# Two batched products in plain float32 instead of three products of rounded parts

### Which function is being tuned?

```python
def L0(x, mask, ...):
    h = relu(bn(conv1d(xT, conv1_w)))                 # 1 tap
    x_conv = relu(bn(conv1d(h, conv2_w, pad=8)) + xT) # 17 taps
    s = x @ w_se.T + b_se
    dist = sq[:, :, None] + sq[:, None, :] - 2.0 * einsum('bnd,bmd->bnm', s, s)
    A = exp(-dist) * mask                             # mask is adj
    msg = relu(x @ w_msg.T + b_msg)
    x_nmp = einsum('bnm,bmd->bnd', A, msg)            # product with the masked attention
    gi, gh = concat(x_conv, x_nmp) @ w_ih.T + b_ih, x @ w_hh.T + b_hh
    ...                                               # r, z, n as in a GRU cell
    return (1.0 - z) * n + z * x
def L1(x, adj, eps, W1, b1, W2, b2):
    aggregated = einsum('bnm,bmd->bnd', adj, x)       # product with the adjacency
    h = relu(((1.0 + eps) * x + aggregated) @ W1 + b1)
    return h @ W2 + b2
x = layernorm(x + L0(x, adj, ...))
x = layernorm(x + L1(x, adj, ...))
```

### Which lines change?

The product of the masked attention and the message, and the aggregation over the adjacency, take their operands in plain float32, one matmul in place of three. The six tiles with the parts are gone, with the operations that wrote them: ScalarE's `msg_hi` becomes the Relu that writes `msg`, its `x1_hi`, `adjT_hi` and `amask_hi` are dropped, so are VectorE's `msg_lo`, `x1_lo` and `amask_lo` and GpSimd's `adjT_lo`. `adjT` has two buffers in turn, which takes the place of the wait for `adjT_lo`. Columns and banks of the products are as they were.

```diff
-        adjT = sb("adjT", [P, BP, 512])
-        adjT_hi = sb("adjT_hi", [P, BP, 512], F32R)
-        adjT_lo = sb("adjT_lo", [P, BP, 512], F32R)
+        adjT = [sb(f"adjT{k}", [P, BP, 512]) for k in range(2)]
...
-            def adjT_second(n):
-
-                pool.wait_ge(adjT_hi_ready, n)
-                pool.tensor_tensor(adjT_lo[:], adjT[:], adjT_hi[:].bitcast(F32), ALU.subtract)\
-                    .then_inc(adjT_lo_ready, 1)
...
                 ins.then_inc(x1_ready, 1)
-                act.wait_ge(x1_ready, n)
-                act.activation(x1_hi[:, ts], x1[:, ts], ACT.Copy).then_inc(x1_hi_ready, 1)
-
-            def adjT_first(n):
-
-                act.wait_ge(adjT_ready, n)
-                act.activation(adjT_hi[:], adjT[:], ACT.Copy).then_inc(adjT_hi_ready, 1)
...
-                    act.activation(msg_hi[:], msg_pre[:], ACT.Relu).then_inc(msg_hi_ready, 1)
+                    act.activation(msg[:], msg_pre[:], ACT.Relu).then_inc(msg_ready, 1)
...
-                if following:
-                    act.wait_ge(masked, i + 2)
-                    act.activation(amask_hi[:], amask[:], ACT.Copy).then_inc(amask_hi_ready, 1)
...
-                    dve.wait_ge(msg_hi_ready, i + 1)
-                    dve.scalar_tensor_tensor(msg_lo[:], msg_pre[:], 0.0, msg_hi[:].bitcast(F32), ALU.max,
-                                             ALU.subtract).then_inc(msg_ready, 1)
-
                     dve.wait_ge(adj_turned, i + 1)
-                    dve.tensor_tensor(amask[:], ps[:, DA:DB + 1, :], expd[:], ALU.mult).then_inc(masked, 1)
-                if previous and following:
-                    x1_second(i)
-                if current:
-
-                    if previous:
-                        dve.wait_ge(adjT_lo_ready, i)
-                    dve.tensor_tensor(adjT[:], ps[:, DA:DB + 1, :],
+                    dve.tensor_tensor(amask[:], ps[:, DA:DB + 1, :], expd[:], ALU.mult).then_inc(amask_ready, 1)
+                    dve.tensor_tensor(adjT[b][:], ps[:, DA:DB + 1, :],
                                       diag[:].rearrange("c b q p m -> c b (q p m)"), ALU.add)\
                         .then_inc(adjT_ready, 1)
 
-                    dve.wait_ge(amask_hi_ready, i + 1)
-                    dve.tensor_tensor(amask_lo[:], amask[:], amask_hi[:].bitcast(F32), ALU.subtract)\
-                        .then_inc(amask_ready, 1)
...
-            x1_second(PAIRS, HALVES[0])
             ln2_residual(PAIRS - 1)
-            x1_second(PAIRS + 1, HALVES[1])
...
-            def batch_products(piece, bank, stationary_hi, stationary_lo, moving_hi, moving_lo):
+            def batch_products(piece, bank, stationary, moving):
 
                 for k in range(piece[0], piece[0] + piece[1]):
                     for q in range(2):
-                        dst, cols = ps[:, bank, k * N:(k + 1) * N], slice(q * N, (q + 1) * N)
-                        hi, lo = stationary_hi[:, 2 * k + q, :], stationary_lo[:, 2 * k + q, :]
-                        pe.matmul(dst, hi, moving_hi[:, k, cols], start=(q == 0), stop=False)
-                        pe.matmul(dst, hi, moving_lo[:, k, cols], start=False, stop=False)
-                        ins = pe.matmul(dst, lo, moving_hi[:, k, cols], start=False, stop=(q == 1))
+                        ins = pe.matmul(ps[:, bank, k * N:(k + 1) * N], stationary[:, 2 * k + q, :],
+                                        moving[:, k, q * N:(q + 1) * N], start=(q == 0), stop=(q == 1))
                 return ins
 
-            def aggregate(n, piece=WHOLE):
-
-                pe.wait_ge(x1_lo_ready, n)
-                pe.wait_ge(adjT_lo_ready, n if piece == WHOLE else PAIRS)
-                batch_products(piece, bank_of(piece, CA, (CA, CB)), x1_hi, x1_lo, adjT_hi, adjT_lo)\
-                    .then_inc(agg_done, 1)
+            def aggregate(n, b, piece=WHOLE):
+
+                pe.wait_ge(x1_ready, n)
+                pe.wait_ge(adjT_ready, n if piece == WHOLE else PAIRS)
+                batch_products(piece, bank_of(piece, CA, (CA, CB)), x1, adjT[b]).then_inc(agg_done, 1)
...
-                    batch_products(WHOLE, GNI, msg_hi, msg_lo, amask_hi, amask_lo).then_inc(xn_done, 1)
+                    batch_products(WHOLE, GNI, msg, amask).then_inc(xn_done, 1)
```

More of the change, by code:

```diff
@@ L128, in build_program @@
         msg_pre = sb("msg_pre", [P, TILES, D])
-        msg_hi = sb("msg_hi", [P, TILES, D], F32R)
-        msg_lo = sb("msg_lo", [P, TILES, D], F32R)
+        msg = sb("msg", [P, TILES, D])
         s_nat = sb("s_nat", [P, TILES, 3])
@@ L137, in build_program @@
         amask = sb("amask", [P, BP, 512])
-        amask_hi = sb("amask_hi", [P, BP, 512], F32R)
-        amask_lo = sb("amask_lo", [P, BP, 512], F32R)
-        adjT = sb("adjT", [P, BP, 512])
-        adjT_hi = sb("adjT_hi", [P, BP, 512], F32R)
-        adjT_lo = sb("adjT_lo", [P, BP, 512], F32R)
+        adjT = [sb(f"adjT{k}", [P, BP, 512]) for k in range(2)]
         x_shifted = sb("x_shifted", [P, T])
@@ L167, in build_program @@
         x1 = sb("x1", [P, TILES, D])
-        x1_hi = sb("x1_hi", [P, TILES, D], F32R)
-        x1_lo = sb("x1_lo", [P, TILES, D], F32R)
         x1b = sb("x1b", [P, TILES, D])
@@ L244, in build_program @@
         z_tanh = sem("z_tanh")
[L245 to L248, removed]
         n_ready = sem("n_ready")
@@ L275, in build_program @@
         msg_ready = sem("msg_ready")
-        x1_lo_ready = sem("x1_lo_ready")
-        masked = sem("masked")
         amask_ready = sem("amask_ready")
@@ L303, in build_program @@
         ln1_shift = sem("ln1_shift")
-        adjT_lo_ready = sem("adjT_lo_ready")
         x1b_ready = sem("x1b_ready")
@@ L482, in iteration @@
                 if current and following:
-                    adjT_second(i + 1)
                     pool.wait_ge(n_ready, i + 1)
@@ L506, in _ @@
             iteration(PAIRS - 1, 1, True, True, False)
-            adjT_second(PAIRS)
             for k in range(BP):
@@ L536, in ln1_apply @@
             def ln1_apply(n, piece=WHOLE):
-                bank, ts = bank_of(piece, GR, (GR, GNH)), tiles_of(piece)
+                bank = bank_of(piece, GR, (GR, GNH))
                 act.wait_ge(ln1_shift, n)
@@ L611, in iteration @@
                     agg_hi(i)
-                    adjT_first(i + 1)
                 if previous and following:
@@ L616, in iteration @@
                     copy_x(i, b)
-                if current and following:
-                    adjT_first(i + 1)
                 if early:
@@ L738, in ln1_statistics @@
                             ln1_sums, ln1_terms, ln1_var)
[L740 to L745, removed]
             def agg_lo(n, piece=WHOLE):
@@ L790, in iteration @@
                 if current:
-                    dve.wait_ge(msg_hi_ready, i + 1)
-                    dve.scalar_tensor_tensor(msg_lo[:], msg_pre[:], 0.0, msg_hi[:].bitcast(F32), ALU.max,
-                                             ALU.subtract).then_inc(msg_ready, 1)
                     dve.wait_ge(adj_turned, i + 1)
-                    dve.tensor_tensor(amask[:], ps[:, DA:DB + 1, :], expd[:], ALU.mult).then_inc(masked, 1)
-                if previous and following:
-                    x1_second(i)
-                if current:
-                    if previous:
-                        dve.wait_ge(adjT_lo_ready, i)
-                    dve.tensor_tensor(adjT[:], ps[:, DA:DB + 1, :],
+                    dve.tensor_tensor(amask[:], ps[:, DA:DB + 1, :], expd[:], ALU.mult).then_inc(amask_ready, 1)
+                    dve.tensor_tensor(adjT[b][:], ps[:, DA:DB + 1, :],
                                       diag[:].rearrange("c b q p m -> c b (q p m)"), ALU.add)\
                         .then_inc(adjT_ready, 1)
-                    dve.wait_ge(amask_hi_ready, i + 1)
-                    dve.tensor_tensor(amask_lo[:], amask[:], amask_hi[:].bitcast(F32), ALU.subtract)\
-                        .then_inc(amask_ready, 1)
                 if previous and following:
                     agg_lo(i)
-                elif previous:
-                    x1_second(i)
                 if current:
@@ L1147, in iteration @@
                 if previous and following:
-                    aggregate(i)
+                    aggregate(i, 1 - b)
                 if current:
@@ L1224, in _ @@
             for k in range(BP):
-                aggregate(PAIRS + k, HALVES[k])
+                aggregate(PAIRS + k, 1, HALVES[k])
             for k in range(BP):
```

### Where does the old version spend its time?

The page is one execution under the profiler, slowest core; times in us unless marked ns, Lnnn a source line. Parts: engine busy times, 40 slices in busy tenths (PEclk is TensorE's granted clock), DMA queues, the critical chain, the costliest instruction groups (busy, mean ns, idle before and its releaser), DMA issues.

```text
span 468.9 us, 8240 instructions
## 1 busy us (share of the span) xinstructions
PE 441.0 (94%) x3019; PEld 401.1 (86%) x3019; DVE 354.4 (76%) x796; ACT 255.5 (54%) x447; POOL 195.4 (42%) x364
## 2 busy tenths in 40 slices
PE   3799899999999999999999999999999999999954
PEld 2698889899898989999898999989899998989843
DVE  1678669688786879778686978778797887869674
ACT  2435553746556464655646474664637366564543
POOL 4303525253452625354262436336252634526332
PEclk9899999999999999999999999999999999999997
DMA  6310010301102020200202010020202002010001
GB/s 165 115 46 24 23 47 1 91 0 41 49 0 89 0 89 0 64 26 0 89 0 89 0 67 22 13 76 0 89 0 77 13 26 64 0 67 1 24 0 45
DMA packets 17168, 19.15 MB, mean 41 GB/s; under 512 B 3299, under 2 KB 12902, under 8 KB 17030
## 3 DMA queue, kind: packets, MB, share of 16 engines
q1 hardware_dynamic: 16310, 17.77, 12.0%
q10 hardware_dynamic: 720, 1.12, 0.8%
q0 software_dynamic: 128, 0.13, 0.3%
HBM read 14.82 MB, written 4.19 MB: 41 GB/s over the span
## 4 chain that ended last, share of the span: by engine, by line
PE 59%; DVE 20%; POOL 12%; ACT 4%; DMA 2%; issue 2%; SPq 1%; DVEq 0%; POOLq 0%
PE ps L982 12%; PE ps L983 11%; PE ps L984 11%; DVE hs L867 4%; DVE r L852 4%; PE ps L1140 3%; PE ps L1043 3%; PE ps L1045 3%; PE ps L1044 3%; DVE u L854 3%; POOL lr L435 2%; DVE w L858 2%; PE ps L1128 2%; ACT r_t L627 2%; PE ps L1114 2%; DMA bn<-in_L_gnn_bn_m_dram 2%
## 5 line engine op out<-in xcount | busy, mean ns | idle before, releaser
L982 PE MATMUL ps<-hs_hi,w_hi 128*128 128x256 f32 x416 | 124.6, 300 | 0.9 <-DVE msg_pre L881 0.9
L984 PE MATMUL ps<-hs_hi,w_lo 128*128 128x256 f32 x416 | 117.9, 283 | 0.0
L983 PE MATMUL ps<-hs_lo,w_hi 128*128 128x256 f32 x416 | 117.7, 283 | 0.0
L467 POOL TENSOR_TENSOR adjT_lo<-adjT,adjT_hi 128x1024 fp32r<-128x1024 f32 x16 | 38.7, 2420 | 142.2 <-ACT adjT_hi L550 142.2
L982 PEld LDWEIGHTS ps<-hs_hi,w_hi 128*128 128x128 f32 x416 | 78.8, 190 | 4.8 <-DVE hs_lo L878 1.1
L983 PEld LDWEIGHTS ps<-hs_lo,w_hi 128*128 128x128 f32 x416 | 78.7, 189 | 0.0
L984 PEld LDWEIGHTS ps<-hs_hi,w_lo 128*128 128x128 f32 x416 | 78.6, 189 | 0.0
L486 POOL TENSOR_TENSOR d<-xT,n_t 128x512 f32<-128x512 f32 x15 | 20.4, 1358 | 41.3 <-ACT n_t L638 41.3
L653 ACT ACTIVATE msg_hi<-msg_pre 128x512 fp32r<-128x512 f32 x16 | 10.1, 632 | 46.2 <-DVE msg_pre L881 46.2
L797 DVE TENSOR_TENSOR amask<-ps,expd 128x1024 f32<-128x1024 f32 x16 | 19.6, 1224 | 20.5 <-PE ps L1140 20.5
L852 DVE TENSOR_SCALAR r<-r_t 128x512 f32<-128x512 f32 x16 | 16.5, 1034 | 22.5 <-ACT r_t L627 22.5
(11 more groups left out here) (172 smaller groups left out, 1281.1 us busy)
## 6 DMA issues: line engine op xcount, KB each, us to landing
adj_nat<-in_adj_dram SPq DMA_DIRECT2D x16, 512.0 KB, 3.6
x_nat<-in_x_dram SPq DMA_DIRECT2D x16, 256.0 KB, 2.7
out_dram<-out_nat SPq DMA_DIRECT2D x15, 256.0 KB, 2.2
conv_nat<-in_L_gnn_conv_w_dram ACTq DMA_DIRECT2D x1, 1088.0 KB, 5.7
ih_nat<-in_L_gnn_w_ih_dram SPq DMA_DIRECT2D x1, 384.0 KB, 7.7
gin<-in_L_gnn_W_dram SPq DMA_DIRECT2D x2, 128.0 KB, 6.1
out_dram<-last_out SPq DMA_DIRECT2D x2, 128.0 KB, 1.7
hh_nat<-in_L_gnn_w_hh_dram SPq DMA_DIRECT2D x1, 192.0 KB, 10.2
```

The lines of the kernel that those rows point to most:

```text
L467: pool.tensor_tensor(adjT_lo[:], adjT[:], adjT_hi[:].bitcast(F32), ALU.subtract)\
L982: pe.matmul(dst, w_hi[:, block_, :], moving_hi, start=start, stop=False)
L983: pe.matmul(dst, w_hi[:, block_, :], moving_lo, start=False, stop=False)
L984: return pe.matmul(dst, w_lo[:, block_, :], moving_hi, start=False, stop=stop)
```

### How fast was the old version?

| | |
|---|---|
| time, median of 3 runs | 468.35 us |
| time of the profiled execution, its span | 468.9 us |
| TensorE (PE) busy | 441.0 us, 94% |
| weight loads (PEld) busy | 401.1 us, 86% |
| VectorE (DVE) busy | 354.4 us, 76% |
| ScalarE (ACT) busy | 255.5 us, 54% |
| GpSimd (POOL) busy | 195.4 us, 42% |
| chain that ended last | PE 59%, DVE 20%, POOL 12%, ACT 4%, DMA 2%, issue 2% |

### What happened to the run time?

Change in run time: +1.2%.

The changed kernel takes 474.77 us (median of 4 runs, 473.52 to 476.01) against 469.0 us for the kernel before in the same comparison (468.35 us in the runs shown first). The ratio is 1.0118, 95% interval 1.0086 to 1.0149: slower by 1.2%, about 5.5 us (5.8 us between the two medians). The forecast was 479.3 us, 475.0 to 483.5: the direction was right and the size about twice the measured one.

The account below looks back on a forecast made before the run. The prediction took TensorE to bound the steady state: 468.35 us, plus 13.3 us for dearer products, minus 2.3 us at the end of the span, gave 479.3 us, range 475.0 to 483.5.

Parts of the forecast that it names:

- TensorE bounds the steady state: Steady iteration: TensorE is busy 26.87 of 27.00 us at full granted clock, so only the two products' TensorE cost counts.
- A plain record streams its columns twice: Plain products on TensorE: 0.111 us a record at 128 columns doubles to 0.22 us at 256.
- The rival: Plain products: 0.111 us is weight load, eight records about 0.9 us, kernel about 451 us; chance one in eight.
- A product costs 0.43 us more than before: Both products on TensorE: eight plain records, likeliest 1.80 us, replace twelve float32r matmuls of 1.37 us.
- the doubled record (1.78): Plain product on TensorE: lower end for eight records, from doubling the 128-column record's 0.111 us.
- a loose upper bound (1.92): Plain product on TensorE: upper end for eight records, from 0.24 us between starts of 512-column float32r matmuls.
- 13.3: Whole kernel's products: 31 x 0.43 us added, for 16 products with the attention and 15 whole aggregations.
- The splits that go from the other engines give nothing back in the steady state: Steady iteration: splits on VectorE, ScalarE and GpSimd lie off the path, so removing them gains nothing.
- At the end of the span some 2.3 us go: Before the last aggregation: x1_hi and x1_lo waits save some 1.8 us; with a shorter TensorE pause, -2.3 us.

### Why was the forecast right in direction and wrong in size?

The change made the kernel slower by 1.2% (ratio 1.0118, interval 1.0086 to 1.0149) because TensorE bounds it, at 26.87 us busy of 27.00 us per iteration, and a product of four plain float32 matmuls of 256 columns costs it 1.73 us where twelve float32r matmuls cost 1.38 (aggregation) and 1.41 to 1.49 us (masked attention). That is the main cause: with the products changed alone and every split (the operations that write the hi and lo parts) kept, an iteration went from 27.00 to 27.63 us and the kernel to 1.021 of before. Part of it came back, because splits went: 2.7 us in the steady state and 2.1 us at the end.

- *TensorE bounds the steady state.* Right, but for waits of 0.46 us an iteration that its busy share hid (below). With every plain product issued twice the iteration grew by 3.45 us: nothing else in it took up the added time.
- *A plain record streams its columns twice, so 256 columns cost 0.22 us against 0.111 at 128.* The mechanism was right. The rival, that 0.111 us is the weight load and that a wider record costs hardly more (451 us in all), fell with the products issued twice: 0.216 us a record, where 0.111 would have given an iteration of 29.2 us and not 30.89. The Trainium skill says in FP8 and Floating Point Precision, TensorE Precision Notes, that true float32 is four passes through the array; two records, each with 0.216 us for 256 columns at the granted 2.4 GHz, hence about two cycles a column, agree.
- *A product costs 0.43 us more than before.* Too large, and the first of two failed steps. It took 1.80 us for the new product, between the doubled record (1.78) and a loose upper bound (1.92), and 1.37 us for both old ones. Measured is 1.73 us, under both bounds: a record of 256 columns costs a little less than two of 128. The old product with the masked attention was dearer than the aggregation. The difference is 0.63 us per iteration, 0.315 each; over 31 products that is 9.8 us and not 13.3. Only 9.1 us of it showed (with the products changed alone, the stretch from the first to the last `lr` transposes, with 29 of them, took 411.29 us against 402.18); from there to the end it took 40.84 against 40.79 us, though TensorE has the last products there.
- *The splits that go from the other engines give nothing back in the steady state.* Wrong, the second failed step. They gave back 0.19 us per iteration (2.7 us over 14), and nearly all of it came from one of them. GpSimd's subtraction for `adjT_lo`, 2.42 us long, ran beside VectorE's r = 0.5 * r_t + 0.5, which then took 1.12 us and not 0.43. r stands ahead of `msg_pre` and of GpSimd's `lr` chain on VectorE, and TensorE waits for both once an iteration; they came 0.17 to 0.18 us earlier, since behind r's 0.69 us VectorE then had to wait for ScalarE. In the kernel before with only that subtraction taken out, r took 0.43 us, the iteration 26.83 us, the kernel 0.9955 of before (0.9933 to 0.9978). With the adjacency's split put back into the changed kernel as work that nobody reads or waits for, r took 1.14 us and the iteration 27.63 instead of 27.44 us. Taking out all splits, with three float32r matmuls kept, gave 26.80 us, 0.03 less than the one subtraction: the splits of VectorE and ScalarE gave next to nothing there.
- *A busy share near 100% hides this.* The forecast took 26.87 of 27.00 us busy to mean that the other engines' work had nothing to give. But busy time is made of modelled durations that overlap: a float32r record is 0.28 us long where the next starts after 0.12, so it covers a wait of up to 0.16 us. By starts the waits are seen: before the change, 0.17 us too much around the matmul that waits for `msg_pre` and 0.29 us ahead of the `lr` transposes, 0.46 us an iteration where the busy time left 0.13 idle.
- *At the end of the span some 2.3 us go, since x1_hi and x1_lo stood before the last aggregation.* The waits were right: neither x1_hi nor x1_lo is in the chain of the end now. From the last `lr` transposes to the end the kernel took 40.79 us before and 38.71 after; with plain products and all splits kept it was 40.84, so the splits are worth 2.1 us there. That the size is so near is in part luck. With the splits gone the chain runs through TensorE's own `gin_out`, whose sixteen records took 3.05 us because the granted clock stood at 0.50 (1.2 GHz) for most of them, against 1.78 us at 1.00 (2.4 GHz) in the steady state; before, the second half's aggregation was slow in the same way. With three float32r matmuls and no splits, where the clock stood at 0.50 for 6.8 us and not 3.4, the end took 39.12 us, only 1.7 less than before.

The ledger from 479.3 us: products -4.2 (9.1 us and not 13.3), GpSimd's subtraction -2.7, the end +0.2, and +0.95 us ahead of the first iteration; the kernel before took 469.0 us and not 468.35 beside the changed one, which is +0.65. The sum is 474.2 us, against 474.8 measured. Without the +0.95 us, of which the forecast had nothing, it would have missed by more.

That term goes with TensorE's granted clock and not with the splits. In the kernel before the clock fell to 0.50 at 15.5 us and was back at 1.00 at 18.9 us; in the changed kernel it fell at 13.5 and was back at 20.4 us. Between 10 and 16 us, while the DMA queues were still loading, TensorE was busy for 2.5 us before and 1.4 us after. The first `lr` transposes started at 25.93 and 26.88 us. In the seven profiled executions they started at 25.93, 26.25, 26.31, 26.57, 26.61, 26.88 and 27.09 us, and the clock was back for good at 18.9, 19.2, 19.6, 20.0, 20.1, 20.4 and 20.8 us: the same order, in no order of which kernel had splits. At those times the distance between records of TensorE's float32 transposes and products of 128 to 132 columns falls from 0.21 us to 0.11. No run changed the start alone, so whether the change has a part in it stays open.

### What carries over to other kernels?

Price a plain float32 matmul by its records: two per matmul, each about twice its columns. Against three float32r matmuls it loses where TensorE is full (1.73 against 1.38 to 1.49 us for a product here), and can win where the splitting engines or the waits for the parts are what ends last, as at the end of this span. Before calling work on an idle engine free, look at what runs beside it: here one GpSimd operation stretched one of VectorE's from 0.43 to 1.12 us. Read small waits on a full engine from distances between starts, not from its busy share.

### What did the runs show of the hardware?

- A plain float32 record on TensorE took 0.111 us at 128 columns and 0.216 us at 256, both at full granted clock: some 0.007 us fixed and 0.0008 us a column. A float32r matmul of 256 columns took 0.115 to 0.12 us, one of 512 columns 0.234 us.
- VectorE's tensor_scalar from SBUF to SBUF (512 float32 a partition, 0.427 us alone) ended by GpSimd's end, and not by its own length, where it ran beside GpSimd's subtraction on SBUF. Started 0.82 to 0.86 us before that one's end, it took 1.11 to 1.14 us; once, started 0.49 us before, 0.77 us; in all of these it ended 0.28 to 0.29 us behind it. Once it started only 0.13 us before, and took its 0.43 us. Two engines that share a bandwidth would not give that: what it lost is what GpSimd had left, less some 0.14 us. The Trainium skill, SBUF — State Buffer, section SBUF: two separate sides, says that the two engines share one pair of ports under an exclusive lock: a VectorE instruction in a mode that uses both port pairs, or with two SBUF inputs against a GpSimd one that reads SBUF, and the GpSimd instruction exclude each other, and whichever starts first keeps the pair for the whole instruction. The traces agree, in each of the kernels with `adjT_lo` and without it (0.43 us each time). The same is seen where both kernels have it: the difference of `hs` (two SBUF inputs) that meets GpSimd's d takes 1.53 us, and the other one 0.43. VectorE's product `amask`, which reads one operand from PSUM, took 1.22 us beside GpSimd's x1b and where it ran alone.
- TensorE's granted clock fell to 0.50 for 3.4 or 6.8 us near the end of every profiled execution, behind pauses of TensorE of some 2.0 and 0.8 us, and again in the last 4 to 7 us; `gin_out`'s sixteen records took 3.05 us in the changed kernel in the first of these stretches, against 1.78 us at 1.00.
